# Edge messages and the sort of edges by target: two stages before, one stage after

**Trace summary.** How to read it: one execution, slowest core, us unless ns; L and a number is a source line. 1 busy time by engine, 2 the same in 40 slices (tenths; PEclk the granted TensorE clock), 3 DMA queues, 4 the chain that set the end, 5 groups by cost and what they waited for, 6 DMA issues and landing times. The chain is left out here.

```text
span 4197.0 us, 58760 instructions
## 1 busy us (share of the span) xinstructions
PE 2904.3 (69%) x12610; PEld 2213.7 (53%) x12610; DVE 1985.4 (47%) x3692; ACT 1501.1 (36%) x2317; POOL 1760.8 (42%) x1485
## 2 busy tenths in 40 slices
PE   3642212646759989788399668898978848975933
PEld 2321112535547767566288544776766537854533
DVE  3632213635642212255566458442225555645878
ACT  3633310016753434333133342333333313325255
POOL 2346645551110034577378316002447737840621
PEclk8755555657869999899799779999989979986965
DMA  7854432026742323477344455232237744446567
GB/s 206 254 140 89 89 96 25 1 61 194 220 124 88 93 86 93 125 218 215 105 126 131 125 165 177 76 93 86 92 113 217 213 123 115 130 115 168 180 189 220
DMA packets 331010, 563.85 MB, mean 134 GB/s; under 512 B 166781, under 2 KB 178434, under 8 KB 313281
## 3 DMA queue, kind: packets, MB, share of 16 engines
q1 hardware_dynamic: 144208, 392.10, 30.6%
q0 software_dynamic: 186048, 165.69, 16.6%
q10 hardware_dynamic: 650, 5.00, 0.4%
HBM read 294.08 MB, written 282.70 MB: 137 GB/s over the span
## 5 line engine op out<-in xcount | busy, mean ns | idle before, releaser
L1662 PE MATMUL psP<-w_high,x_high 128*125 128x512 f32 x1920 | 777.8, 405 | 204.6 <-PEq L1658 203.4
L1662 PE MATMUL psP<-w_high,x_low 128*125 128x512 f32 x1920 | 764.7, 398 | 0.0
L1662 PE MATMUL psP<-w_low,x_high 128*125 128x512 f32 x1920 | 763.2, 397 | 0.0
L1614 DVE TENSOR_TENSOR x_low<-xT,x_high 128x1000 fp32r<-128x1000 f32 (+1 forms) x320 | 300.6, 940 | 734.1 <-DVEq L1612 734.1
L1572 ACT ACTIVATE row<-psP 125x512 f32<-125x512 f32 x480 | 287.7, 599 | 814.3 <-ACTq L1571 814.3
L1662 PEld LDWEIGHTS psP<-w_high,x_high 128*125 128x125 f32 x1920 | 359.9, 187 | 350.7 <-issue 265.9
L1606 POOL TENSOR_TENSOR row<-row,bias_row 125x512 f32<-125x512 f32 x160 | 206.6, 1291 | 784.4 <-POOLq L1605 784.4
L1662 PEld LDWEIGHTS psP<-w_high,x_low 128*125 128x125 f32 x1920 | 360.0, 187 | 93.1
L1662 PEld LDWEIGHTS psP<-w_low,x_high 128*125 128x125 f32 x1920 | 361.0, 188 | 85.1
L1562 ACT ACTIVATE x_high<-xT 128x1000 fp32r (+3 forms) x320 | 266.0, 833 | 159.9 <-ACTq L1557 134.2
L608 PE MATMUL psR<-edge,same 125*125 125x256 f32 x160 | 73.5, 639 | 312.0 <-PEq L606 312.0
(11 more groups left out here) (300 smaller groups left out, 5354.7 us busy)
## 6 DMA issues: line engine op xcount, KB each, us to landing
k<-row SPq DMA_DIRECT2D x160, 224.0 KB
q<-row SPq DMA_DIRECT2D x160, 224.0 KB
v<-row SPq DMA_DIRECT2D x160, 224.0 KB
attn_rows<-agg SPq DMA_DIRECT2D x40, 896.0 KB
x_rows<-x_rows SPq DMA_DIRECT2D x80, 448.0 KB
agg_l<-xT SPq DMA_DIRECT2D x40, 448.0 KB
agg<-xT SPq DMA_DIRECT2D x20, 896.0 KB
xin_d<-in_x SPq DMA_DIRECT2D x40, 448.0 KB
```

What stands on the lines that cost most here:

```text
L1614: nc.vector.tensor_tensor(x_low[:, b], xs, x_high[:, b], ALU.subtract).then_inc(s["split_ready"], 1)
L1662: last = nc.tensor.matmul(psP[k % 4][0:PARTS], x[:, b, c, j * PARTS:(j + 1) * PARTS], w[:, c], start=n == 0, stop=n == len(parts) - 1)
```

**Old kernel.**

| what | value |
|---|---|
| median of the timed runs | 4207.87 us |
| profiled execution, its time and its span | 4198.77 us, span 4197.0 us |
| busy PE, DVE (VectorE), ACT (ScalarE), POOL (GpSimd) | 69%, 47%, 36%, 42% of the span |
| edge stage: scatters of `summed` (L775), start of the first and of the last | 260.0 and 691.5 us |
| landing of one such scatter after its issue, median | 6.2 us |
| sort: first instruction of it on VectorE in the rows (copy of `src_i`, L898) | 702.4 us |
| sort: `pair` copied for the scatters (L1031), first and last start | 782.4 and 897.4 us |
| 300 to 700 us: POOL busy in each 100 us | 67.49, 67.01, 44.84, 60.81 us |
| 700 to 900 us: POOL busy in each 100 us | 37.57, 79.90 us |
| 300 to 900 us: granted TensorE clock in each 100 us | 0.58, 0.57, 0.55, 0.57, 0.57, 0.59 |
| transposes of `attn_rows` (L2052), x640 in two layers: PE busy, idle before | 118.7 us, 135.7 us, of it 89.6 up to the wait of L2050 |

**Reference program.**

```python
# L0 (idx_i = src, idx_j = dst), F = 32; hs, hv: projections of relu(layernorm(x))
s, v = hs[idx_j], hv[idx_j]
ys, yv = Yr_ij[:, 0], Yr_ij[:, 1:4]
t_s1, t_s2 = s * ys[:, None], einsum('efc,ec->ef', v, yv) * IS3
t_v1, t_v2 = s[:, :, None] * yv[:, None, :], v * ys[:, None, None]
h = softplus(f_ij @ W1 + b1) - LOG2
Wf = ((h @ W2 + b2) * rcut_ij[:, None]).reshape(-1, F, 6)
edge = concatenate([t_s1*Wf0, t_s2*Wf1, t_v1*Wf2, t_v2*Wf3, ...])   # the rest is not used by the output
agg = segment_sum(edge, idx_i, num_segments=n)
...
# L1, for each of 2 layers
scores = einsum('ehd,ehd->eh', q[dst], k[src])
m = segment_max(scores, dst);  p = exp(scores - m[dst]);  w = p / (segment_sum(p, dst)[dst] + 1e-16)
agg = segment_sum(w[:, :, None] * v[src], dst)
x = batchnorm(x + agg @ Wo.T + bo);  ...
```

**Change tried.**

`sort_edges` is gone as a stage of its own, and its work is cut into pieces that are interleaved with the groups of `l0_edges` on each engine (loops are unrolled in Python). Groups 0 to 7 also count 2 or 3 groups of the sort each, groups 8 to 19 rank and place two each (the last one: one). GpSimd issues gathers and scatters only, in turn, with the index read from the tables without a copy; gathers run three groups ahead, in four buffers. PSUM tiles of the edge stage that were double are now single. Counting earlier equal targets is one VectorE instruction per tile, where it was a compare, a multiplication on GpSimd and a reduction. One table per group of four tiles replaces one table per tile. Sorted pairs are no longer scattered by DMA: VectorE writes one-hot rows and one-hot columns times the values, and PE adds their products up in PSUM over all 80 tiles; two small transfers give the neighbours. In `add_attention` the rows read from `agg` have four buffers for two.

```diff
 l0_edges:
+    AHEAD = 4
+    COUNTED = (2, 3, 2, 3, 2, 3, 2, 3) + (0,) * 12
+    RANKED = (0,) * 8 + (2, 2, 2, 2, 2, 2, 2, 2, 2, 2, 2, 1)
-    psH = ps("psH", 2, ...); psW = ps("psW", 2, ...); psR = ps("psR", 4, [128, 2, AGG])
+    psH, psW = one of each; psR = ps("psR", 2, [128, 2, AGG]); psU, psT, psG, psP: one of each
...
     # PE, group g
+            for g in range(GROUPS):
+                if g + 2 < GROUPS:
+                    hidden_of(g + 2)
+                if g + 1 < GROUPS:
+                    filters(g + 1)
+                sums(g)
+                for q in of(COUNTED, g):
+                    count_group(q)
...
+                for q in of(RANKED, g):
+                    if 1 <= q <= GROUPS:
+                        look_up(q - 1)
+                    if q < GROUPS:
+                        additions(q)
+                    if q >= 3:
+                        place(q - 3)
+            def look_up(q):
+                # after row_T_ready and psG_free
+                for j in range(GROUP):
+                    look = nc.tensor.matmul(psG[0:PARTS, j], row_T[:, q % 2, j * PARTS:(j + 1) * PARTS], tables[:, q % 3], ...)
+            def additions(q):
+                # after in_row_ready
+                for j in range(GROUP):
+                    last = nc.tensor.transpose(psT[0:ROWS, j * PARTS:(j + 1) * PARTS], in_row[:, q % 2, j], T.ident[0:PARTS, 0:PARTS])
+                # after table_ready
+                for j in range(GROUP):
+                    last = nc.tensor.matmul(psN, in_row[:, q % 2, j], in_column[:, q * GROUP + j], start=j == 0, stop=j == GROUP - 1)
+            def place(q):
+                # after hot_ready
+                for j in range(GROUP):
+                    last = nc.tensor.matmul(psP[0:PARTS], row_hot[:, q % 2, j], pair_hot[:, q % 2, j],
+                                            start=q == 0 and j == 0, stop=q == GROUPS - 1 and j == GROUP - 1)
...
     # VectorE
+            def count_group(q):
+                do(tt(in_column[:, tiles], iota..., bcast(column[:, tiles], COLS), ALU.is_equal), rows_of_group(q))
+                def earlier(j):
+                    tile, n, at = q * GROUP + j, (j + 1) * PARTS, j * (j + 1) // 2 * PARTS
+                    return stt(equal[:, at:at + n], dst_q[:, ...:... + n], T.dst_f[:, tile + 1:tile + 2],
+                               mask[:, GROUP * PARTS - n:], ALU.is_equal, ALU.mult, accum_out=before[:, tile:tile + 1])
+                do(*(earlier(j) for j in range(GROUP)))
+            def next_table(q):
+                # after psU_ready
+                do(tt(tables[:, q % 3], tables[:, (q - 1) % 3], psN, ALU.add))
+            def positions(q):
+                # after psG_ready
+                def look(j):
+                    return stt(equal[...], psG[0:PARTS, j], 1.0, in_column[:, tile], ALU.mult, ALU.mult, accum_out=rank[:, tile:tile + 1])
+                do(*(look(j) for j in range(GROUP)))
+                dve.sem_inc(s["psG_free"], 1)
+                do(tt(rank, rank, before, ALU.add))
+                do(ts(to_row, rank, 1/TILES, ...)); do(ts(to_row, to_row, ROUND)); do(ts(to_row, to_row, -ROUND)); do(stt(to_col, ...))
+                for j in range(GROUP):
+                    hots.append(ts(row_hot[:, q % 2, j], iota, to_row[:, tile:tile + 1], None, ALU.is_equal))
+                    for k, value in ((0, src of tile), (1, dst of tile)):
+                        hots.append(ts(pair_hot[:, q % 2, j, k * TILES:(k + 1) * TILES], iota[:, 0:TILES], to_col[:, tile:tile + 1],
+                                       value, ALU.is_equal, ALU.mult))
+                do(*hots)
+            for g in range(GROUPS):
+                products(g)
+                if g + 2 < GROUPS:
+                    half(g + 2)
+                for q in of(COUNTED, g):
+                    count_group(q)
+                    if q == GROUPS - 1:
+                        first_table()
+                for q in of(RANKED, g):
+                    if q < GROUPS:
+                        do(rows_of_group(q))
+                    if 1 <= q < GROUPS:
+                        next_table(q)
+                    if 2 <= q < GROUPS + 2:
+                        positions(q - 2)
...
     # GpSimd
-            gather(0, 0)
-            gather(1, 1)
-            scatter(0, 0, True)
-            with pool.Fori(0, GROUPS // 2 - 1) as i:
-                for k, b in enumerate((1, 0)):
-                    gather(i * 2 + k + 2, 1 - b)
-                    scatter(i * 2 + k + 1, b, False)
+            for g in range(AHEAD - 1):
+                for j in range(GROUP):
+                    gather(g, j)
+            for g in range(GROUPS):
+                pool.wait_ge(s["summed_ready"], 1)
+                ahead = g + AHEAD - 1
+                if g > 0 and ahead < GROUPS:
+                    pool.wait_ge(s["msg_free"], 1)
+                for j in range(GROUP):
+                    scatter(g, j)
+                    if ahead < GROUPS:
+                        gather(ahead, j)
...
-def sort_edges(chip, sb, ps, T):
...
 add_attention:
-    rows = sb("attn_rows", [PARTS, 2, GROUP, D])
+    rows = sb("attn_rows", [PARTS, 4, GROUP, D])
...
```

More of the change, by code:

```diff
@@ L539, in l0_edges, with carve @@
     summed = sb("summed", [PARTS, 2, GROUP, AGG])
[L540 to L543, removed]
+    rows, row_before, row_after = sb("rows", [PARTS, TILES, 2], I32), sb("row_before", [PARTS, 2], I32), sb("row_after", [PARTS, 2], I32)
+    room = [TILES * D // GROUPS]
+    def carve(parts, shape):
+        n = math.prod(shape)
+        piece = T.zeros[0:parts, room[0]:room[0] + n]
+        room[0] += n
+        if len(shape) == 1:
+            return piece
+        if len(shape) == 2:
+            return piece.rearrange("p (a b) -> p a b", a=shape[0])
+        return piece.rearrange("p (a b c) -> p a b c", a=shape[0], b=shape[1])
@@ new lines, in l0_edges @@
+    in_column, dst_q = T.earlier, T.srcq_i.rearrange("p t q -> p (t q)")
+    in_row = carve(PARTS, [2, GROUP, ROWS])
+    row_T = carve(ROWS, [2, GROUP * PARTS])
+    tables = carve(ROWS, [3, COLS])
+    row_hot = carve(PARTS, [2, GROUP, PARTS])
+    pair_hot = carve(PARTS, [2, GROUP, 2 * TILES])
+    equal = carve(PARTS, [PARTS + 2 * PARTS + 3 * PARTS + 4 * PARTS])
+    iota, mask, upper, ones = carve(PARTS, [COLS]), carve(PARTS, [GROUP * PARTS]), carve(ROWS, [ROWS]), carve(PARTS, [COLS])
+    count, running, start = (carve(ROWS, [COLS]) for _ in range(3))
@@ new lines, in l0_edges @@
+    offset = carve(ROWS, [1])
+    row, column, before, rank, to_row, to_col = (carve(PARTS, [TILES]) for _ in range(6))
+    psH = ps("psH", 1, [F, GROUP * PARTS])[0]
+    psW = ps("psW", 1, [128, GROUP, 4 * F])[0]
+    psR = ps("psR", 2, [128, 2, AGG])
+    psU = ps("psU", 1, [128, COLS + 1])[0]
+    psT, psG = ps("psT_s", 1, [128, GROUP * PARTS])[0], ps("psG", 1, [128, GROUP, COLS])[0]
+    psP = ps("psP", 1, [128, 2 * TILES])[0]
+    psN, psOff = psU[0:ROWS, 0:COLS], psU[0:ROWS, COLS:COLS + 1]
@@ L547, in l0_edges @@
     s = {n: chip.sem(n) for n in names}
     radial_in, radial_free = chip.sem2("radial_in"), chip.sem2("radial_free")
-    msg_in = [chip.counted(f"msg_in_{b}", 0)[0] for b in range(2)]
+    dsts_in = [chip.sem(f"dsts_in_{n}") for n in range(GROUPS // 4)]
+    sorted_in, pairs_out = chip.sem("sorted_in"), chip.sem("pairs_out")
+    msg_in = [chip.counted(f"msg_in_{n}", 0)[0] for n in range(AHEAD)]
     added = [chip.counted(f"added_{b}", 0)[0] for b in range(2)]
@@ L552, in l0_edges, with of @@
     ones_ready = chip.sem("ones_ready")
+    def of(table, g):
+        return range(sum(table[:g]), sum(table[:g + 1]))
     with nc.Block() as block:
@@ L557, in _, with load @@
         def _(sp):
[L558 to L563, removed]
-            zeroed = chip.sem("zeroed")
[L565 to L571, removed]
+            def load(g):
+                b = g % 2
+                if g >= 2:
+                    sp.wait_ge(radial_free[b], 1)
+                    sp.sem_inc(radial_free[b], -1)
+                sp.dma_start(radial[:, b], edge_radial[:, g * (GROUP * PARTS):(g + 1) * (GROUP * PARTS)]).then_inc(radial_in[b], 16)
+            zeroed = chip.sem("zeroed")
+            dsts = dst_tiled.rearrange("t p -> (t p)")
+            load(0)
+            load(1)
+            span = 4 * GROUP * PARTS
+            for n in range(GROUPS // 4):
+                sp.dma_start(dst_q[:, n * span:(n + 1) * span], dsts[n * span:(n + 1) * span].unsqueeze(0).to_broadcast([PARTS, span]))\
+                    .then_inc(dsts_in[n], 16)
+            for g in range(GROUPS):
+                if g + 2 < GROUPS:
+                    load(g + 2)
+                zero_rows(sp, T, T.agg, D, g, zeroed)
             rows_dma(sp, T.agg[N:N + PARTS, :], T.zeros[:, 0:D], zeroed)
[L573 to L576, removed]
             for b in range(2):
@@ L612, in _ @@
+            def place(q):
+                pe.wait_ge(s["hot_ready"], 1)
+                pe.sem_inc(s["hot_ready"], -1)
```

(129 more changed lines are left out.)

488 lines of the change are left out of this document (143 added, 345 removed).

**Predicted.** GpSimd and DMA queues bound the edge stage before; VectorE with PE would after. The merged stage saves 270 us and the attention's row buffers 20: 4208 - 270 - 20, about 3918 us, range 3860 to 3990.

**After the run.** Run time went down by 6.1%.

The kernel takes 3945.83 us (median of 4 runs, 3942.41 to 3949.77) against 4203.93 us before (4 runs): ratio 0.9388, 95% interval 0.9368 to 0.9409, 258 us less. The profiled execution has a span of 3948.0 us, 249.0 us less.

What follows compares the result with a forecast made beforehand.

Steps and rivals of the forecast that it cites:

- the row buffers in the attention: Attention: four row buffers take part of the 89.6 us in which PE waited for them, 20 us estimated.
- Main cause of the gain: Merged stage: the sort's work fills VectorE's idle time, some 13 us per group before; stage ends 270 us earlier.
- The new edge stage: Edge stage: GpSimd's floor 15.8 us per group; 7.8 us between scatters to one table, over the 6.2 us landing.
- The 22 us per group: Edge stage before the change: (691.5 - 260.0)/19.5, about 22 us per group, bound by GpSimd and DMA queues.
- The start of the stage: Merged stage: groups started at about 248 us; no stall counted, only 4 us for the first table.
- Counting groups: Merged stage, first eight groups: 2.5 sort groups at some 3.8 us make 17 us each, just over GpSimd.
- Ranking groups: Merged stage, ranking: two sort groups of about 6.5 us and 7.4 us of products, 20.5 us; eleven counted.
- PE's round trip: Ranking: a round trip to PE at the low clock raises a sort group from some 5.3 to about 6.5 us.
- The sum for the stage: Merged stage: 8 x 17 + 11 x 20.5 + 14 = 375 us, plus first table and tail, ending near 643 us.
- the first table: Merged stage: 4 us added to the 375 us of groups for the first table.
- the tail: End of the merged stage: 15 us, besides the 14 us that closes the sum of groups.
- The way to slower: Merged stage: cross-engine waits and delayed GpSimd issues, 35 us per group, kernel about 4240 us; chance of slower 0.03.

**Why the prediction was right in direction and 28 us short.**

The forecast was 3918 us in a range of 3860 to 3990; the kernel took 3945.8. That the miss is only 28 us is in part luck: the merged stage ended 60 us later than forecast, and 19 us came back because the row buffers in the attention gave 39 us where 20 were estimated. The other 13 us are no step of the prediction: the medians fell by 9 us more than the profiled spans, and the median of before is 4 us lower with its fourth run.

**Main cause of the gain: VectorE's and PE's idle time in the edge stage took the sort.** Before, VectorE stood 278 us in front of message products while gathers came one group ahead, and the sort then ran alone for 211 us. With the new edge stage but the sort kept as a stage behind it the kernel took 4097.6 us: merging is worth 152 us (161 by the ratios to before), of 258 in all. It is overlap and not a cheaper sort for these engines: the sort added 179.5 us of VectorE's work and 134.7 us of PE's to the stage, more than the 120.0 and 117.7 it had as a stage of its own, and the stage grew by only 59 us. The prediction said this, without splitting it from the next item.

**The new edge stage, 57 us.** The prediction had four scatters and four gathers in turn at 15.8 us per group and no more waits for landings. Measured without the sort: 17.9 us per group, and the edge stage ended 57 us earlier. The wait for landings fell from 85.8 to 5.7 us in the kernel after, as said, but not only by the new order. The 22 us per group that the prediction read as the pace of the stage before is a mean over a pace of 20.4 us and two slow groups, 33 us longer together. Early in the first of them the sync queue issued a broadcast of 5 MB of targets, and one landing wait of 36.8 us followed. The change moves this broadcast to the start of the stage. That the broadcast made these two groups slow is read from the times and was not tested alone.

**The start of the stage: the step that was missed, about 20 us.** The prediction let the groups begin at 248 us and follow at once. First products came at 253.3 us, but group 0 lasted 38.6 us instead of the 15.5 of the other groups in which two groups of the sort are counted. Radial rows stood in the sync queue behind 5 MB of broadcast targets, and PE waited 31 us for them. With the broadcasts put in one per group, the first scatter came 19.9 us earlier, the last 17.7 us earlier, and the kernel took 3931.8 us, 14 us less by medians and 5 by the ratios to before. The Trainium skill says in "DMA: Bandwidth & Descriptors", Queues, rings and completion order, that on each DMA engine descriptors of a ring are consumed in ring order. By that rule the traces agree, with the rows' matmul at 276.0 us behind five broadcasts and at 251.2 us behind one. The prediction has no term for this order.

**Counting groups: right.** 17 us were forecast per group. Groups in which two groups of the sort are counted took 15.5 to 15.7 us and those with three 19.2 to 19.8, 17.5 on average.

**Ranking groups: right limit, mis-sized term.** The prediction had 20.5 us per group: 7.4 us of products and twice 6.5 us for four tiles of the sort (a sort group), 5.3 of them VectorE's own and the rest a round trip to PE. It measured 24.2 us. Products and the second half of the softplus took about 7.6 us, and a sort group 7.6 to 8.1 us on VectorE alone. The 5.3 us were the term that was too small. In a sort group of 7.9 us the compare, the table addition and the look-ups took 1.7 us, five steps on 125 x 4 values 1.5 us (0.16 to 0.22 us each, and 0.15 for each wait for its own result), the twelve one-hots 2.9 us (0.34 to 0.41 us each on average, overlapping), and the waits ahead of these pieces 1.8 us. Beside 0.49 us for the compare and 0.28 for the addition, which came out so, the prediction gave no price for a piece, so which of them it had too low is open. That PE's round trip adds to VectorE's work per sort group was wrong: it runs beside it, and from 450 to 650 us the table addition never stood longer than 0.4 us in front of PE's sums. Without the 240 one-hots and PE's 80 products that place the pairs the kernel took only 25 us less (3920.7), as waits for PE and ScalarE grew from 3.1 to 6.8 us per group and became the limit, 3 us per group below VectorE's. Without these products alone the change was too small to tell (ratio 0.9367, 0.9342 to 0.9391, for 0.9388). Ten times the excess of 3.7 us makes 37 us; the first ranking group, which had no positions to look up yet, took 11.8 us and gave 9 back.

**The sum for the stage.** It was put to end at 643 us and ended at 703. Of the 60 us, 28 are the start (5 until the first products, 23 of the stall), 2.5 the counting groups with the first table (142.5 us for 140), 28 the ranking groups (253.5 for 225.5) and 2 the tail (703.3 - 672.4 = 30.9 for 29).

**Row buffers in the attention: right cause, too small.** 20 us were estimated; with two buffers put back alone the kernel took 3976.2 us, 30 us more (39 by the ratios), and the stretch that holds both residual stages went from 1446.5 back to 1483.3 us, for 1486.8 before.

**The way to slower did not come.** It needed 35 us per group and gathers and scatters delayed by a busy VectorE. Gathers took 1.36 us for 1.31 before, but 1.34 already in the new edge stage without the sort's work, and scatters 2.03 for 2.04.

**Where GpSimd's relief counts.** With the placement given back to GpSimd inside the merged stage, the kernel took 3991.1 us, 45 us more (54 by the ratios), at 29.0 us per ranking group with GpSimd's queue full. Twelve one-hots (3.3 us of VectorE) against four scatters (6.1 us of GpSimd) per sort group is what the change exchanged, and in this merged stage the engine that was fuller with its share set the pace.

**What to carry to other kernels.**

Before two stages are merged, add up for each engine the work of both per group, with its waits on its own results (0.15 to 0.7 us each here). Small steps on VectorE cost little less for few elements: 0.16 to 0.27 us on average for 125 x 4 values here, 0.34 for 125 x 125. The stage then runs at the fullest engine, and what the next fullest takes limits what relieving it can give back. Look at what each queue holds ahead of the first small transfer that the pipeline needs: bulk loads with late users go in one by one, behind it. And take a stage's pace from its single groups before it is called a pace: here a mean of 22 us was 20.4 and two slow groups.

**What the runs showed of the hardware that was not expected.**

PE's granted clock in the ranking part was lower where PE had less work. The windows from 450 to 650 us (PE, PEld, DVE, ACT, POOL busy with counts, granted clock, DMA share, GB/s), first of the kernel after, then without the placing products:

```profile
450.00:650.00 200.00, 133.11 (x601) 111.47 (x602) 137.45 (x531) 53.77 (x72) 115.79 (x70) 0.72 0.40 79
```
```profile
450.00:650.00 200.00, 123.47 (x486) 96.14 (x486) 140.78 (x551) 54.38 (x73) 120.19 (x72) 0.60 0.41 80
```

With 115 matmuls fewer the clock was 0.60 of full speed for 0.72, and a look-up product took 413 ns for 372 on average. Without the one-hots as well it was 0.60 with 509 matmuls, and a look-up product took 418 ns; with the broadcasts in turn and all of the sort's work it was 0.74 with 618. Leaving work out of PE came with slower products in the rest; how much of those runs' possible gain went this way was not measured apart. Both levels of the clock, 1.2 and 2.4 GHz, are mixed in such a mean.

Bulk loads in the queue also hold the engine that issues them: the issue of a radial row's DMA took 10.23 us on the sync queue right behind the five broadcasts, and 0.28 to 0.29 us with the broadcasts in turn. The five broadcasts themselves took 10.04 us to issue in the first case. The same row's issue with the broadcasts in turn:

```profile
238.32 0.28 SPq L602 DMA_DIRECT2D radial<-in_radial  x1
```
